# Softmax attention: the bf16 parts of the row maxima made by GpSimd in place of VectorE, with the sign moved into the k stack

### What does this kernel compute?

```python
def _L0_attn_a_ref(x, W, b):
    qkv = jnp.einsum('btc,oc->bto', x, W) + b
    q, k, v = jnp.split(qkv, 3, axis=-1)
    ...                                    # to heads: (B, H, T, D), D = 8
    att = jnp.einsum('bhtd,bhsd->bhts', q, k) / math.sqrt(D)
    causal = jnp.tril(jnp.ones((T, T), dtype=bool))
    att = jnp.where(causal, att, -jnp.inf)
    att = jax.nn.softmax(att, axis=-1)
    y = jnp.einsum('bhts,bhsd->bhtd', att, v)
    return y.transpose(0, 2, 1, 3).reshape(B, T, C)

x = L0_attn_a_x
x = x + _L0_attn_a_ref(_layernorm(x, axis=-1), L0_attn_a_W, L0_attn_a_b)
x = x + _L0_ffn_ref(_layernorm(x, axis=-1), ...)      # shared expert and top 2 of 8
x = x + _L0_attn_b_ref(_layernorm(x, axis=-1), ...)   # linear attention in chunks
x = x + _L0_ffn_ref(_layernorm(x, axis=-1), ...)
```

### What does the change do?

The four cuts of a group move from VectorE to GpSimd. They stand there at the head of step 4u - 3, ahead of that step's masks. The multiplication by minus one goes away: the parts are now those of the maximum itself, made by a copy, a subtraction, a copy and a subtraction, and the three rows of the k stack beside them hold minus one in place of one. Semaphores and their counts stay as they are.

```diff
-TWO_ONES = float(np.array([0x3F803F80], np.uint32).view(np.float32)[0])
+MINUS_ONES = float(np.array([0xBF80BF80], np.uint32).view(np.float32)[0])
...
-    eng.memset(a.k_stack[n][KROWS:MROWS, :, :].bitcast(F32), TWO_ONES).then_inc(cleared, 1)
+    eng.memset(a.k_stack[n][KROWS:MROWS, :, :].bitcast(F32), MINUS_ONES).then_inc(cleared, 1)
...
             @block.gpsimd
             def _(pool):
+                def cut_maxima(i, u):
+
+                    top = row_max[:, u % 2]
+                    cut = lambda m: max_parts[:, :, m, :]
+                    pool.wait_ge(rows_reduced, upto(i, 2 * PP * 16, 2 * PP * PU * (u + 1)))
+                    pool.sem_inc(g.passed_pool, 1)
+                    pool.wait_ge(max_turned, upto(i, 4, u))
+                    pool.sem_inc(g.passed_pool, 1)
+                    pool.tensor_copy(cut(0), top).then_inc(max_step, 1)
+                    pool.wait_ge(max_step, upto(i, 16, 4 * u + 1))
+                    pool.sem_inc(g.passed_pool, 1)
+                    pool.tensor_tensor(max_left[:, :, :], top, cut(0), ALU.subtract).then_inc(max_step, 1)
+                    pool.wait_ge(max_step, upto(i, 16, 4 * u + 2))
+                    pool.sem_inc(g.passed_pool, 1)
+                    pool.tensor_copy(cut(1), max_left[:, :, :]).then_inc(max_step, 1)
+                    pool.wait_ge(max_step, upto(i, 16, 4 * u + 3))
+                    pool.sem_inc(g.passed_pool, 1)
+                    pool.tensor_tensor(cut(2), max_left[:, :, :], cut(1), ALU.subtract).then_inc(max_step, 1)
+
                 def step(i, s):
+                    u = falls(i, s, 4, -3, NU)
+                    if u is not None:
+                        cut_maxima(i, u)
...
-                def cut_maxima(i, u, n):
-
-                    top = row_max[:, u % 2]
-                    cut = lambda m: max_parts[:, :, m, :]
-                    if n == 0:
-                        dve.wait_ge(rows_reduced, upto(i, 2 * PP * 16, 2 * PP * PU * (u + 1)))
-
-                        dve.wait_ge(max_turned, upto(i, 4, u))
-                        dve.tensor_scalar(cut(0), top, -1.0, None, ALU.mult).then_inc(max_step, 1)
-                    elif n == 1:
-                        dve.wait_ge(max_step, upto(i, 16, 4 * u + 1))
-                        dve.scalar_tensor_tensor(out=max_left[:, :, :], in0=top, scalar=-1.0, in1=cut(0),
-                                                 op0=ALU.mult, op1=ALU.subtract).then_inc(max_step, 1)
-                    elif n == 2:
-                        dve.wait_ge(max_step, upto(i, 16, 4 * u + 2))
-                        dve.tensor_copy(cut(1), max_left[:, :, :]).then_inc(max_step, 1)
-                    else:
-                        dve.wait_ge(max_step, upto(i, 16, 4 * u + 3))
-                        dve.tensor_tensor(cut(2), max_left[:, :, :], cut(1), ALU.subtract).then_inc(max_step, 1)
-
                 def step(i, s):
...
-                        u = falls(i, s, 4, -3, NU)
-                        if u is not None and n < 4:
-                            cut_maxima(i, u, n)
```

### What does the profiler show before the change?

How to read it: one execution, slowest core, us unless ns; L and a number is a source line. 1 busy time by engine, 2 the same in 40 slices (tenths; PEclk the granted TensorE clock), 3 DMA queues, 4 the chain that set the end, 5 groups by cost and what they waited for, 6 DMA issues and landing times. The chain is left out here.

```text
span 1797.1 us, 44814 instructions
## 1 busy us (share of the span) xinstructions
PE 1645.5 (92%) x15789; PEld 1011.7 (56%) x15789; DVE 1203.3 (67%) x3119; ACT 926.8 (52%) x1458; POOL 368.6 (21%) x525
## 2 busy tenths in 40 slices
PE   1599898989898999699999799999999998899999
PEld 0355454545454554266665467767667676566665
DVE  4677676768686877287787456656555554677775
ACT  1167675767676776444444255545445453344443
POOL 5134343434343433200001000000000000100000
PEclk9799999999999999899999899999999999799999
DMA  3745333334343442000000000000000000000000
GB/s 60 139 71 67 63 56 56 55 57 61 54 64 54 64 64 29 2 1 1 0 0 0 1 2 2 2 3 2 3 3 2 3 2 2 1 24 0 23 23 24
DMA packets 59434, 51.20 MB, mean 28 GB/s; under 512 B 8019, under 2 KB 57702, under 8 KB 59238
## 3 DMA queue, kind: packets, MB, share of 16 engines
q1 hardware_dynamic: 57696, 47.36, 16.5%
q10 hardware_dynamic: 1542, 1.08, 0.3%
HBM read 5.68 MB, written 4.19 MB: 5 GB/s over the span
## 5 line engine op out<-in xcount | busy, mean ns | idle before, releaser
L495 ACT ACTIVATE probs<-ps_exp 128x512 f32<-128x512 f32 x640 | 367.3, 598 | 205.4 <-PE ps_exp L688 196.3
L662 PE MATMUL ps_max<-k_stack,q_stack 96*128 96x512 bf16 (+3 forms) x1024 | 278.9, 313 | 66.9 <-issue 27.8
L1313 DVE TENSOR_TENSOR l_attn<-l_ps_attn,causal 128x1024 f32<-128x1024 f32 x128 | 156.7, 1225 | 191.5 <-PE l_ps_attn L1411 191.4
L688 PE MATMUL ps_exp<-q_stack,k_stack 99*128 99x512 bf16 (+3 forms) x1024 | 249.6, 306 | 5.1 <-ACT probs L495 3.3
L572 DVE TENSOR_REDUCE row_max<-ps_max 128x1 f32<-128x512 f32 x256 | 174.8, 683 | 94.6 <-PE ps_max L664 94.4
L662 PEld LDWEIGHTS ps_max<-k_stack,q_stack 96*128 96x128 bf16 x1024 | 102.1, 100 | 235.8 <-issue 63.7
L939 ACT ACTIVATE f_silu<-f_ps_gate 128x512 f32<-128x512 f32 x160 | 95.6, 598 | 227.5 <-PE f_ps_gate L1086 226.7
L664 PE MATMUL ps_max<-mask_neg,ident_bf 128*128 128x128 bf16 x1024 | 198.7, 226 | 0.0
L1072 PEld LDWEIGHTS f_ps_out<-w_down,f_hidden 128*128 128x128 f32 x1280 | 164.9, 191 | 55.4 <-issue 38.6
L724 PE MATMUL ps_pv<-probs,v_aug 128*32 128x512 f32 (+3 forms) x2048 | 194.2, 452 | 1.6 <-POOL probs L449 1.5
L575 DVE TENSOR_REDUCE row_max<-ps_max 128x1 f32<-128x384 f32 x256 | 141.0, 551 | 67.3 <-PE ps_max L664 65.0
(11 more groups left out here) (163 smaller groups left out, 2438.1 us busy)
## 6 DMA issues: line engine op xcount, KB each, us to landing
q_stack<-parts SPq DMA_DIRECT2D x288, 64.0 KB
k_stack<-parts SPq DMA_DIRECT2D x288, 64.0 KB
out_x<-x_all SPq DMA_DIRECT2D x3, 1024.0 KB, 5.1
x_all<-in_L_attn_a_x SPq DMA_DIRECT2D x1, 768.0 KB, 4.7
q_stack<-max_rows ACTq DMA_DIRECT2D x32, 24.0 KB
out_x<-x_all SPq DMA_DIRECT2D x1, 512.0 KB, 3.2
out_x<-x_all SPq DMA_DIRECT2D x2, 256.0 KB, 2.3
x_all<-in_L_attn_a_x ACTq DMA_DIRECT2D x1, 256.0 KB, 3.0
```

Source lines behind the costliest of these rows:

```text
L495: act.activation(dst, src, ACT.Exp, scale=SCALE).then_inc(exp_done, 1)
L662: pe.matmul(bank[:, col:col + 128 * (j + 1)], qs[0:KROWS, hl, 128 * j:128 * j + 128], ks[0:KROWS, hl, 0:128 * (j + 1)], start=True, stop=F ...
L688: return pe.matmul(bank[:, col:col + T - 128 * j], ks[0:MROWS, hl, 128 * j:128 * j + 128], qs[0:MROWS, hl, 128 * j:T], start=True, stop=True)
L1313: dve.tensor_tensor(attn[:, u % 2, k].rearrange("p r j t -> p (r j) t"), ps_attn[:, :, :].rearrange("p r (j t) -> p (r j) t", j=TILES), g. ...
```

### How fast was the old version?

| | before |
|---|---|
| median time | 1802.55 us |
| profiled execution: its own time, span | 1799.04 us, 1797.1 us |
| busy: PE, DVE, ACT, POOL | 1645.5, 1203.3, 926.8, 368.6 us |
| 400 to 500 us: PE, DVE, ACT, POOL busy | 94.50, 74.67, 67.95, 42.67 us |
| 400 to 500 us: granted TensorE clock | 0.97 of full speed |
| instructions of VectorE, of GpSimd | 3119, 525 |

### Faster or slower?

The kernel needs nearly the same time, 0.36% more.

| | before | after |
|---|---|---|
| median time, 6 runs each | 1801.97 us | 1808.69 us |
| profiled execution, span | 1797.1 us | 1805.3 us |
| busy PE, DVE, ACT, POOL | 1645.5, 1203.3, 926.8, 368.6 us | 1647.7, 1190.3, 927.1, 397.1 us |

The changed kernel is slower: ratio 1.0036 (95% interval 1.0023 to 1.0049), so about 6.7 us or 0.4%. A later comparison gave 1809.37 us, ratio 1.0038 (1.0024 to 1.0052).

The account below looks back on a forecast made before the run. The prediction took TensorE to set the pace in the softmax stage. Its waits for the parts were to fall from 8.1 to some 4 us, about -4 us, a little lost at the last group: 1799 us, range 1790 to 1811.

Parts of the forecast that it names:

- What bounds the stage: Softmax stage, about 60 to 760 us: TensorE sets the pace, with no gap before the transposes at 415.94.
- -4 us of waits for the parts: Softmax stage: TensorE's waits for the last cutting instruction fall from 8.1 to some 4 us, about -4 us in sum.
- That GpSimd has the room for the four operations: GpSimd between masks, idle 2.81 us: a chain of 2.2 us ends near 415.7, and the next masks aren't delayed.
- the 25 at most that were named: VectorE, softmax stage: four small instructions fewer in each of 32 groups, at most about 25 us of busy time.
- The gain: Softmax stage: part of TensorE's 8.1 us of waiting and small VectorE stalls come back, about -4 us.
- The strongest way to the other side: All 32 groups: GpSimd's small operations cost 0.2 us more each, parts 0.6 us late, about 1813 us; slower by over 0.2%: 0.28.

### Why was the prediction wrong?

The forecast was 1799 us, some 3 us faster, and the kernel took 1808.69 us against 1801.97 before.

- **What bounds the stage.** The forecast took TensorE's own pace as the limit through the whole softmax stage and judged it by one stretch at 408 to 420 us; its sum had one term, -4 us of waits for the parts, and none for the fill. That holds in the stretch. It doesn't hold in the first 130 us, where TensorE waits for the transfers that fill the q and k stacks; the forecast never looked at that part. This is the step that failed: the fill was put at nothing, and behind it, at the third group, the changed kernel was 6.98 us late. The time lies inside the stated range of 1790 to 1811 us, but on the other side of the kernel before, to which the forecast had given a chance of 0.28.
- **The main cause of the slowdown.** In the changed kernel the stack transfers of the third group ran at 70 GB/s and not at 100, with a DMA busy share of 0.58 against 0.44, though SyncE issued them within 0.5 us of the same time. The 100 GB/s are the pace at which SyncE issues them, so the transfers had kept step with their issuing and now fell behind it. TensorE waited 7.5 us for them where it had waited 2.4, and 1.5 us more for the next rows of maxima: 6.6 us together, where the medians differ by 6.7. In a second pair of traces the waits were 8.0 and 1.0 us against 2.7. With the weights' loads moved behind these transfers in both kernels no such wait was left in either in 84 to 127 us, and they took 1800.35 us (before) and 1800.38 (changed), level within some 3 us; without the move they stood at 1802.12 and 1809.37 us. So the loss is in the fill, and a cost of the cuts on GpSimd in the other groups can't be seen.
- **That GpSimd has the room for the four operations.** Right. Its chain took 1.53 us where 2.2 were estimated: the copies 0.21 us each (0.25 assumed), the subtractions 0.25 (0.35 assumed, from a straight line through 256 and 512 elements), the gaps 0.18 to 0.25 (0.34 assumed from another pair of instructions). The parts were ready 0.9 us ahead of TensorE, and the next masks weren't delayed: GpSimd was idle for 1.33 us ahead of them. VectorE's busy time fell by 13.0 us, of the 25 at most that were named. At 32 elements a subtraction took 248 ns on GpSimd where VectorE's took 176 to 181 ns, a ratio of 1.4. The Trainium skill (GPSIMD Engine Reference, "Performance versus the Vector engine") gives 4497 against 2293 ns for an addition at 2048 elements, 1.96 times; this case has no run at that size.
- **The gain.** TensorE's waits for the parts fell from 8.1 to 0.3 us, by more than the 4 us assumed, but the time between the third and the last group of the stage fell by only 1.7 us in the first pair of traces, rose by 0.9 in the second and fell by 4.1 in the pair with the weights moved. The medians of that last pair don't differ. Over the eleven traces of the two kernels and their variants that time was 597.6 to 601.3 us where VectorE cuts and 595.3 to 601.4 us where GpSimd does. A gain of the size forecast can neither be shown nor excluded: what comes behind the last group, nearly all of it the same program, differs by 4.3 us between two executions of the kernel before.
- **The strongest way to the other side.** It was put as parts that come 0.6 us late in all 32 groups, with TensorE waiting 19 us. The parts came early; TensorE waited 0.3 us for them. The kernel was slower by another way, the wait for the stack transfers in the fill, which wasn't named.
- **Why the transfers ran slower.** Open. Making the first group's four cuts in one row on VectorE, with nothing on GpSimd, was enough: 78 GB/s, a wait of 6.7 us, 1807.0 us against 1802.9. So no work on GpSimd is needed for it; nor is an early cut, as GpSimd's cuts of the first group held back to 77.70 us left it at 79 GB/s and 1806.0 us. With the weights' loads moved, the changed kernel had the higher rate too, 100 GB/s, with its early cut. What all this has in common wasn't found. That the small transfer of the first group's rows sets the rate by its order or distance was tried, and is refuted in these forms: in the changed kernel the rate stayed at 78 GB/s when it was sent 0.02 or 0.79 us behind the first stack transfer, and in the kernel before it stayed at 100 GB/s when it was sent 1.48 us behind in place of 0.32 (1803.2 us). The Trainium skill (DMA: Bandwidth & Descriptors, "Issuing engines are not separate DMA queues") says that transfers issued by different engines run on the same 16 DMA engines and interleave. That made the rows' transfer the suspect; no run here shows that its place among the others matters for their rate, though a distance of 0.32 us was never met in the changed kernel.

### What carries over to other kernels?

Read the fill of a software pipeline apart from its steady stretch: a landmark per group, set side by side for two kernels, showed in one table that all of the loss in this stage lay between the first and the third group. A change off the critical path can meet a wait for DMA there that is worth more than all that it saves later: here the first group's rows left 0.7 us earlier, and the wait grew by 5 us. Set the rate of a stream of transfers beside the rate at which they are issued: that tells whether they keep step or pile up. If a kernel waits for transfers in its fill, put the ones that nothing needs yet behind them: here that took 0.1 to 0.2% off the kernel before (1802.12 to 1800.35 us, ratio 0.9982), and 0.5% off the changed one (1809.37 to 1800.38 us).

### What did the runs show of the hardware?

The same transfers of 64 KB, those of groups 2 and 3 (counted from 0), issued at the same spacing of about 0.65 us, moved in 84 to 100 us either at 99 to 100 GB/s with a DMA busy share of 0.43 to 0.45 (three traces: the kernel before twice, and with its rows' transfer shifted) or at 69 to 79 GB/s with a share of 0.57 to 0.58 (six traces, in kernels whose first group was cut at another time or on another engine). Within a run the rate hardly changed over that stretch (in steps of 4 us 95 to 103 GB/s in the kernel before, 69 to 71 in the changed one). The upper rate is that of the issuing, some 101 GB/s. At the lower rate the DMA engines were busy 1.9 times as long for the same bytes (0.58 / 70 against 0.44 / 100, an estimate from the two shares and rates). Neither rate belongs to a kernel: the kernel before moved those of group 4 at 71 GB/s with a share of 0.56 (112 to 128 us), and the changed kernel moved them at 96 GB/s with 0.57 in one trace (120 to 126 us) and at 100 with 0.41 in the other (120 to 128 us). From the last group's copy to the end of the span, nearly all of it layers unchanged in every run, the executions took from 1077.8 to 1086.9 us, so a single trace can't show a difference of a few us in total time.
